# Graph convolution: column numbers read from PSUM, the fifth sums of both slots in one bank, and a wait on TensorE

**Profile.** The page is one execution under the profiler, slowest core; times in us unless marked ns, Lnnn a source line. Parts: engine busy times, 40 slices in busy tenths (PEclk is TensorE's granted clock), DMA queues, the critical chain, the costliest instruction groups (busy, mean ns, idle before and its releaser), DMA issues.

```text
span 16482.1 us, 246267 instructions
## 1 busy us (share of the span) xinstructions
PE 9549.3 (58%) x42773; PEld 5532.6 (34%) x42773; DVE 7361.8 (45%) x18684; ACT 5536.2 (34%) x16598; POOL 12287.1 (75%) x12870
## 2 busy tenths in 40 slices
PE   4555555555555555555555555555566666666667
PEld 2222222223222222222322222222255555655556
DVE  4333333333333333333333333333357666666666
ACT  2333333333333333333333333333324444444443
POOL 6777777776777777777677777777767777777776
PEclk5555555555555555555555555555558888888888
DMA  2111111111111111111111111111136666666664
GB/s 58 26 26 26 26 26 26 26 26 30 26 26 26 26 26 26 26 26 26 30 26 26 26 26 26 26 26 26 26 99 166 164 165 163 164 164 163 162 164 126
DMA packets 1072889, 1028.00 MB, mean 62 GB/s; under 512 B 352686, under 2 KB 848334, under 8 KB 1071948
## 3 DMA queue, kind: packets, MB, share of 16 engines
q0 software_dynamic: 403424, 516.30, 15.1%
q1 hardware_dynamic: 668720, 504.52, 10.9%
q10 hardware_dynamic: 416, 4.43, 0.1%
HBM read 987.28 MB, written 36.87 MB: 62 GB/s over the span
## 4 chain that ended last, share of the span: by engine, by line
POOL 68%; issue 24%; DVE 2%; PE 2%; POOLq 2%; DMA 1%; DVEq 0%; ACT 0%; SPq 0%; ACTq 0%
POOL gathered L428 68%; DMA gathered<-src_table,idx 1%; PE psum L718 1%; POOLq L434 0%; POOLq L449 0%; DVE scratch L1037 0%; POOLq L433 0%; DVE acc L943 0%; POOLq L435 0%; POOL first_dst L428 0%; DMA xs<-x 0%; DVEq L930 0%; DMA first_dst<-h_table,node_idx 0%; PE psum L710 0%; PE psum L824 0%
## 5 line engine op out<-in xcount | busy, mean ns | idle before, releaser
L428 POOL DMA_INDIRECT gathered<-h_table,idx x9375 | 8957.1, 955 | 2956.1 <-issue 2889.5
L703 PE MATMUL psum<-pick,msg 128*65 128x128 f32 x18750 | 6410.4, 445 | 5427.4 <-ACT msg L560 5231.3
L943 DVE TENSOR_TENSOR acc<-acc,psum 65x128 f32 (+1 forms) x12500 | 3530.0, 282 | 6654.6 <-PE psum L703 5325.9
L560 ACT ACTIVATE msg<-gathered,w 128x64 f32<-128x64 f32 x9375 | 3264.5, 348 | 8085.1 <-DMA gathered<-h_table,idx 8084.8
L703 PEld LDWEIGHTS psum<-pick,msg 128*65 128x65 f32 x18750 | 2763.8, 209 | 9073.4 <-issue 7221.8
L428 POOL DMA_INDIRECT gathered<-src_table,idx x3125 | 3133.5, 1003 | 954.3 <-issue 939.7
L925 DVE TENSOR_TENSOR pick<-psum,rel 128x640 f32<-128x640 f32 x1875 | 1545.8, 825 | 1262.4 <-issue 1261.7
L793 PE MATMUL psum<-pick,msg 128*64 128x128 f32 x6250 | 959.9, 309 | 1087.4 <-DVE msg L1053 1086.3
L784 PE MATMUL psum<-w_edge,attr 128*128 128x128 f32 x6250 | 1586.8, 340 | 0.0
L782 PE MATMUL psum<-w,scratch 128*128 128x128 bf16 x9375 | 1187.5, 243 | 269.2 <-DMA w<-dst_by_rank 263.0
L793 PEld LDWEIGHTS psum<-pick,msg 128*64 128x64 f32 x6250 | 787.3, 155 | 1199.4 <-issue 1179.1
(11 more groups left out here) (125 smaller groups left out, 2507.5 us busy)
## 6 DMA issues: line engine op xcount, KB each, us to landing
w<-dst_by_rank SPq DMA_DIRECT2D x3125, 96.0 KB
gathered<-h_table,idx POOLq DMA_INDIRECT x9375
first_dst<-rel_rows SPq DMA_DIRECT2D x625, 160.0 KB
gathered<-src_table,idx POOLq DMA_INDIRECT x3125
attr<-attr_t SPq DMA_DIRECT2D x625, 80.0 KB
dst_by_rank<-first_dst SPq DMA_DIRECT2D x15, 672.0 KB, 3.2
h_table<-h SPq DMA_DIRECT2D x42, 224.0 KB
h_table<-h SPq DMA_DIRECT2D x4, 1568.0 KB
```

Of the source, the lines that this page charges most:

```text
L428: pool.indirect_dma_start(out=out_ap, out_offset=None, in_=table, in_offset=bass.IndirectOffsetOnAxis(ap=index, axis=0)).then_inc(done, 16)
L560: nc.scalar.activation(msg[:, q % SLOTS, j, 0:FEAT], gathered[:, k, 0:FEAT], ACT.Copy, scale=w[:, bass.ds(t + j, 1)]).then_inc(slot_free, 1)
L703: pe.matmul(ps_sums[q % SLOTS][0:FEAT + 1, j, :], msg[:, q % SLOTS, j, :], pick[:, q, j, :], start=True, stop=True).then_inc(sums_ready, 1)
L943: v.tensor_tensor(to, to, ps_sum[0:height, j, :], ALU.add).then_inc(sums_added, 1)
```

**Old kernel.**

| what | value |
|---|---|
| time of the profiled execution | 16483.92 us |
| its span | 16482.1 us |
| GpSimd busy | 12287.1 us (75%) |
| TensorE matmul busy | 9549.3 us (58%) |
| VectorE busy | 7361.8 us (45%) |
| chain that ended last | POOL 68%, issue 24%, DVE 2%, PE 2% |
| 12600 to 14600 us (convolution): TensorE, VectorE, GpSimd busy | 1338.96, 1378.67, 1532.97 of 2000 us |
| the same stretch: granted TensorE clock, DMA share | 0.87, 0.61 |
| convolution pick, L925, mean of one | 820 ns |
| L1045, L1047, L1053 (VectorE, both inputs in SBUF), mean of one | 493, 485, 493 ns |

**Reference program.**

```python
h = relu(layernorm(x))
for _ in range(3):                                    # the hops
    h = segment_sum(h[src] * edge_weight[:, None], dst)
x = x + h
h = relu(layernorm(x))                                # the convolution
z = concat([h[dst], h[src], edge_attr])
msg = sigmoid(z @ Wf + bf) * softplus(z @ Ws + bs)
x = x + relu((segment_sum(msg, dst) + h) @ Wm + bm)
```

**Patch.** The column numbers are copied once to PSUM, at elements 1536 to 1663 (`iota_conv`), and the convolution's picks read that copy. The five sums of an odd group lay at 1024 to 1663; the fifth now lies at 640 to 767, in the bank (of 512 elements) that also holds the even groups' fifth sum at 512 to 639. TensorE waits, before the fifth sum of a group, until VectorE has added all sums of the group before it. The hops keep their layout and order.

```diff
+        conv_sums = [[psum[:, a:a + P] for a in (*range(0, 512, P), 512)], [psum[:, a:a + P] for a in (*range(1024, 1536, P), 640)]]
+        iota_conv = psum[:, 1536:1536 + P]
...
                 pe.wait_ge(sums_added, g * GROUP + (PHASE0 + CREDIT - GROUP))
                 for j in range(GROUP):
-                    pe.matmul(ps_sums[s][0:FEAT, j, :], msg[:, s, j, 0:FEAT], pick[:, o % GROUPS_IN_BODY, j, :],
+                    if j == GROUP - 1:
+                        pe.wait_ge(sums_added, g * GROUP + (PHASE0 + CREDIT))
+                    pe.matmul(conv_sums[s][j][0:FEAT], msg[:, s, j, 0:FEAT], pick[:, o % GROUPS_IN_BODY, j, :],
                               start=True, stop=True).then_inc(sums_ready, 1)
...
-                    v.tensor_tensor(to, to, ps_sum[0:height, j, :], ALU.add).then_inc(sums_added, 1)
+                    v.tensor_tensor(to, to, ps_sum[j][0:height], ALU.add).then_inc(sums_added, 1)
...
-                    make_picks(g + 3, (o + 3) % GROUPS_IN_BODY, iota[:, :])
+                    make_picks(g + 3, (o + 3) % GROUPS_IN_BODY, iota_conv)
                     turn_pick(g + 3, (o + 3) % 2, i * (CONV_BODY // 2) + ((o + 3) // 2 + 1))
                 if looped or g:
-                    add_sums(g * GROUP + (HOPS * TILES - GROUP), ranks, FEAT, ps_sums[(o - 1) % 2])
-
+                    add_sums(g * GROUP + (HOPS * TILES - GROUP), ranks, FEAT, conv_sums[(o - 1) % 2])
+
+            step(v.tensor_copy(iota_conv, iota[:, :]))
             for g in range(3):
-                make_picks(g, g, iota[:, :])
+                make_picks(g, g, iota_conv)
```

More of the change, by code:

```diff
@@ L958, in hop_step @@
                     make_picks(g + 2, (q + 2) % GROUPS_IN_BODY, iota_ps)
-                add_sums(hop * TILES + g * GROUP, ranks, FEAT + 1, ps_sums[q % SLOTS])
+                add_sums(hop * TILES + g * GROUP, ranks, FEAT + 1, [ps_sums[q % SLOTS][:, j, :] for j in range(GROUP)])
             dve.wait_ge(rel_copied, len(chunks))
@@ L1088, in _ @@
                 conv_step(CONV_ROUNDS, o)
-            add_sums((GROUPS - 1) * GROUP + HOPS * TILES, load_bases(GROUPS - 1), FEAT, ps_sums[(GROUPS - 1) % 2])
+            add_sums((GROUPS - 1) * GROUP + HOPS * TILES, load_bases(GROUPS - 1), FEAT, conv_sums[(GROUPS - 1) % 2])
             dve.wait_ge(sums_added, (HOPS + 1) * TILES + CREDIT)
```

**Outcome.** Run time stayed within half a per cent, down by 0.28%.

The changed kernel takes 16471.19 us, the median of 12 runs (16440.9 to 16477.69), against 16505.69 us for the kernel before in 12 runs (16491.26 to 16533.4). The ratio is 0.9972, with a 95% interval of 0.9964 to 0.998: about 46 us faster, 0.28%. The two medians lie 34.5 us apart. The profiled execution took 16457.35 us, its span is 16455.6 us.

What follows compares the result with a forecast made beforehand. GpSimd's gathers were taken to bound the convolution. Of their 150 us of extra time, 83 us were given to the picks and removed, the TensorE wait costing nothing: 16410 us, range 16355 to 16475.

Steps and rivals of the forecast that it cites:

- The bound: Convolution: GpSimd issues one gather after another, 1003 ns each with 0.30 us of issue between, and hardly waits.
- the 48 ns: Convolution's gathers: 1003 ns against 955 in the hops, about 150 us over 3125 gathers, put down to holds by VectorE operations.
- the pick's own time: Convolution's pick on VectorE: reading from PSUM should make it no slower; the hops' picks from PSUM take 825 ns.
- the wait on TensorE: Before a group's fifth sum: some 1.2 us a group, expected to cost nothing because TensorE idles 1.76 us before the sums.
- The rule for one hold: A gather starting during a two-SBUF-input VectorE operation is held until about its end, the first 0.13 us costing nothing.
- the three other operations "stay": Three other VectorE operations with both inputs in SBUF, 0.49 us each: their holds, 0.05 us a group each, stay.
- what the pick lets go: Convolution's gathers: 0.19 us a group held by picks under the rule, scaled to 83 us of gain.
- the scaling: Rule's 0.34 us a group, 214 us in all, exceeds the measured 150 us; the pick gets 0.19 / 0.34, 83 us.
- the take-over: Rival in the convolution: the other three operations hold more gathers once picks hold none; gain below 0.3%, chance 0.22.

**Why the prediction was right on the cause and wrong on the size.**

**The main cause.** The convolution is bound by the rate at which GpSimd issues gathers, and a gather is stretched when it starts while VectorE runs an operation with both inputs in SBUF. The pick read from PSUM holds none: the time by which picks stretched gathers fell from 0.193 to 0.001 us a group of five. But three other operations took up half of that: those that finish the gate's logarithms and multiply the messages, still with both inputs in SBUF, rose from 0.048 to 0.149. The whole falls by 0.093 us in each of 625 groups, 58 us, and the convolution, from its first gather to its last, became 54.5 us shorter in each of two pairs of traces; the gathers' own busy time fell by 55.2 us and the idle time before them stayed. With the picks put back on SBUF, and all else of the change kept, the kernel took 16500.58 us, a ratio of 1.0001 to the kernel before, and the three operations' share fell back to 0.043. With these three on PSUM as well as the picks (two terms of the gate left out), the convolution's gathers took 958 ns, near the 955 of the hops, and the kernel 16367.92 us.

The Trainium skill ("SBUF — State Buffer", section "Who interferes with whom") says that "a DVE instruction with two SBUF inputs contends with a GpSimd instruction that reads SBUF"; DVE is VectorE. The trace agrees: in the kernel before, gathers that start beside such an operation take up to 0.66 us more (1.61 us the longest), and those beside one with an input in PSUM 0.95 to 0.97 us.

**What held.** The bound (GpSimd's gathers); the cause of the 48 ns by which gathers of the convolution were longer than those of the hops; the pick's own time (820 ns from SBUF, 817 from PSUM); and the wait on TensorE, priced at 1.2 us a group and no cost: TensorE waited 637.7 us for the adds in 527 groups, 1.2 us each, and with the wait kept and the picks back on SBUF the convolution was no longer than before (4083.7 against 4085.9 us). The rule for one hold (time left of the operation, less 0.13 us) gave the pick 0.19 us a group, and the trace has 0.193.

**The step that failed** is that the three other operations "stay". The prediction took the gain as what the pick lets go, 83 us; what more the three would hold once the picks hold none is no term of its sum. They took over 0.101 us a group, 63 us in 625 groups, of the 120 us that the picks let go.

The step before it, the scaling, erred the other way. The rule gave the pick 0.19 and the three others 0.15 us a group, 0.34 together; that was more than the 150 us measured for all gathers, so the prediction cut both in the same proportion, to 83 us for the pick. But in the kernel before, the pick held all of its 0.19, and the three only a third of their 0.15 (0.048). With the pick at its measured 120 us and nothing taken over, the sum would have missed by more. So the two errors partly cancel, and the forecast of 16410 us, 86 us less than before, came nearer than its steps deserve. The prediction named the take-over as a rival that leaves a gain below 0.3%, with a chance of 0.22, and this is what came: 0.28%.

That the three hold 0.149 us after the change, as the rule had said of them (0.15), is luck: the rule, with gathers starting evenly in time, gave 0.05 to each, and they have 0.100 (the product of the messages), 0.045 and 0.004.

How the three came to hold more can be read from the starts of the gathers. The product and the pick behind it last 1.23 us together, and a gather starts every 1.26 us or so: about one a group falls into that stretch. Before, 371 of them in 520 groups started during the pick and 144 during the product; after, 212 in 527 groups during the pick, unharmed, and 297 during the product. That a held gather shifts the later ones against VectorE's steps, and that the place where they settle moved from the pick to the product, fits these counts; the path by which it does so was not tested.

**The time of the whole kernel shows less of the 55 us:** 46 us by the ratio, 34.5 us between the medians. The rest of the kernel varies by as much. The stage behind the last gather took 108 or 136 us by TensorE's granted clock in its last third, in either kernel, and the median of the kernel before was 16505.69 us in one set of 12 runs and 16485.77 us in another of 13. Nothing in the prediction stood for the 28 us of the last stage, which are half of the change's effect.

**What to carry to other kernels.**

Where GpSimd issues indirect DMAs without a pause, look for VectorE operations with two inputs in SBUF: compare the mean of one gather between a stage with them and a stage without, and move one input of each to PSUM. When one of several operations that hold the same engine is taken away, give those that stay a term of their own: here they took up half of what the first let go. Neither their share of the old total nor an even spread of starts gave what each of them would hold. And compare the stage that was changed between two traces before comparing whole times, since a stage far from the change can move by half as much.

**What the runs showed of the hardware.**

TensorE's clock at the end of the same work differed from run to run. In three traces of kernels with the change and in one without, it stayed at the lower level (0.50 to 0.51) to the end, and the stage took 135.9 to 136.4 us; in one trace of each kernel it rose to the upper level some 34 us before the end, and the stage took 108.3 and 109.0 us. In all six, TensorE had been busy nearly throughout, at the lower level, for 50 us and more before that place in the work.

In these traces a gather was held only by an operation that began before it. One that started 0.07 us ahead of a pick from SBUF, in the kernel before, took 0.97 us, though the pick ran beside nearly all of it:

```profile
14023.59 0.97 POOL L428 DMA_INDIRECT gathered<-src_table,idx  x1 [0.31 <-issue]
14023.66 0.82 DVE L925 TENSOR_TENSOR pick<-iota,rel 128x640 f32<-128x640 f32 x1
```

Between 12600 and 16000 us of that trace, 733 gathers started beside no operation with two inputs in SBUF and up to 0.9 us ahead of one; none of them took more than 0.97 us. Nor did the gather hold the pick: 427 picks from SBUF that began while a gather ran took 819 ns on the mean, the 93 others 822 ns.
